# A decoder layer on eight cores: a split first load, projections by tile, rotation by side, and another order in the last stages

## The chip, the cores and the metric

The kernel runs on the 8 cores of one Trainium2 chip. Each core computes one sequence of the batch on its own; the cores exchange nothing. The metric is the device time of the slowest core in microseconds (us), taken as the median of several runs.

## What is computed

x is 8 x 256 x 128; per core 256 tokens of 128 features, in two tiles of 128 tokens. Three residual blocks, each on a layer norm without weights:

```python
def reference(x, ctx, mask, ...):
    x = x + self_attention(layernorm(x))                 # 16 heads of 8, causal
    x = x + cross(layernorm(x), ctx, ctx, mask)          # q from x, k and v from ctx
    x = x + ffn(layernorm(x))                            # silu gate, 128 -> 384 -> 128
...
    # self_attention: qk = x @ qk_w + qk_b; attn = softmax(causal(q k^T / sqrt(8)))
    new_attn = resid_gain * attn + skip_gain * eye - centre_gain * uniform
    out = (new_attn @ v) @ cproj_w
...
    # cross: kan_linear on concat(q, k, v), rope on queries and keys, softmax, kan_linear
    def kan_linear(x, base_w, spline_w, spline_scaler):
        base = silu(x) @ base_w.T
        spline = b_splines(x, grid).reshape(n, -1) @ (spline_w * spline_scaler[..., None]).reshape(o, -1).T
        return base + spline
...
    # ffn: integer weights / 127
    return (silu(x @ wg.T) * (x @ wu.T)) @ wd.T
```

## The kernel before

Each engine has its own list of instructions, written by hand in the order in which it runs them (`nc.Block`, from line 675); semaphores (`Event`, lines 89 to 96) tie the lists together, and an engine that waits holds back all that stands behind in its list. All the data of a core fits on the chip: SyncE issues 25 loads in one row on one queue (lines 681 to 702) and at the end two stores.

GpSimd (lines 709 to 767) scales the spline weights: for each of eight planes it multiplies two chunks of 128 x 384 by the scaler as they land (`scale`, line 726) and adds them (735); keys and values share the context, so their weights sum. Then follow the eight chunks for x, the first of the output weights, and the silu factors of the spline layers (`pool_silu`, lines 531 to 536).

Self-attention: VectorE runs the ten small steps of the first norm for both tiles in turn (`Norm.dve`), TensorE transposes each tile, ScalarE copies it back, and then `project` (927 to 933) makes keys and queries of both tiles in three products of 256 columns. Queries are copied four times, once for each lane (a head modulo 4) with the other lanes set to zero, two lanes by VectorE (1139) and two by ScalarE (785). The causal mask is put in PSUM by a product before the scores add to it (`pe_masks`). A unit is a group of heads of one tile: `pe_scores`, `dve_max` (row maximum), `act_exp`, `pe_turn` (transpose), a copy out by VectorE or ScalarE, `pe_values`. The values of four groups of a tile lie in one PSUM bank; ScalarE copies out the first two groups (`act_values`), and TensorE waits for that before it writes the other two (373, 374).

Cross attention: `Splines` computes eight spline planes and a silu plane of a tile (ScalarE: folds, distances, squares; VectorE: clips, cubes, basis, planes), `kan_qk` (960 to 971) multiplies them in nine steps with the weights, for the query side (n = 0) and the key side (n = 1), into one bank for each tile. `rope_sides` (1151) multiplies a side by sine and cosine, `rotate` (984) turns the sine part, `rope_sum` (1158) adds. After the last step of a tile `kan_done` releases VectorE for both sides. TensorE waits for both cosines of the second tile (1083) before the first scores.

Output layer, third norm and feed-forward layer: `output` (990) takes nine steps for each tile, each behind a `warm_up` (174: a product of zeros of 512 columns that goes nowhere). VectorE finishes the planes of both tiles, runs all ten norm steps of the first tile, adds the second residual, and runs the ten steps of the second (1252 to 1273). `widen` (1000) makes three gate and three up products for a tile, ScalarE's `gate` the silu of all 384 columns, VectorE's `gated` the product, `down` (1010) the last three products.

Of the kernel before, what the change touches and what calls it, by code (L numbers as in the profile page):

```python
# [8 lines left out]
ACT = mybir.ActivationFunctionType  # L9
# [89 lines left out]
def build(nc, a, out):  # L99
    with ExitStack() as ctx:  # L100
# [58 lines left out]
        ld = {n: sem("ld_" + n) for n in ("first", "qk_w", "masks", "attn", "uniform", "ctx", "scaler", "scaler_x", "base",  # L159
# [86 lines left out]
        class Attention:  # L246


            def __init__(self, name, units, sign, score_banks, turn_banks, values_bank, out_banks, flip_places, act_outs, values_free):
                self.units, self.sign = units, sign  # L250
                self.score_banks, self.turn_banks, self.values_bank = score_banks, turn_banks, values_bank
                self.out_banks, self.flip_places = out_banks, flip_places
# [111 lines left out]
            def pe_values(self, pe, t, g):  # L364
# [4 lines left out]
                if g == 0:  # L369
                    await_(pe, self.v_ready, nk - 1)  # L370
                    if t:
                        pe.wait_ge(*self.values_free)
                elif g == HG // 2:
                    await_(pe, self.pv_out, t, 1)
                for kt in range(nk):
                    for l in range(HL):
                        last = nc.tensor.matmul(self.values_bank[l * ROWS:(l + 1) * ROWS, g * P:(g + 1) * P],  # L377
# [3 lines left out]

            def act_values(self, act, t, half):
                groups = slice(half * 2, half * 2 + 2)
                await_(act, self.pv, t, half * 2 + 2)
                nc.scalar.activation(o_group[t][:, groups].rearrange("p g q -> p (g q)"), self.values_bank[:, half * 2 * P:(half + 1) * 2 * P],  # L385
# [217 lines left out]
        norm1 = Norm("norm1", [banks[7], banks[5]])  # L603
        norm2 = Norm("norm2", [banks[6], banks[4]])
# [3 lines left out]
        def by_lanes(t):  # L608
# [3 lines left out]
                                 1.0, [*banks[0:3], banks[6]], banks[3:5], banks[5], [banks[5], banks[3]], [(banks[5], 0), (banks[5], 0)],  # L612
                                 (6, 10), (x2_added.sem, 1))
        cross = CrossAttention("cross", by_lanes(0) + by_lanes(1),
                               -1.0, [banks[5], banks[0], *banks[6:8], banks[1]], banks[3:5], banks[2], [banks[2], banks[0]],
# [23 lines left out]
        q_bank, k_bank = [banks[3], banks[5]], banks[4]  # L639
# [8 lines left out]
        kan_done = event("kan_done")  # L648
# [4 lines left out]
        kan_bank = [banks[0], banks[1]]  # L653
        rot_bank = [[banks[5], banks[7]], [banks[4], banks[0]]]
# [11 lines left out]
        gate_done = event("gate_done")  # L666
        up_done = event("up_done")
        silu_done = event("silu_done")
        h_done = event("h_done")
# [3 lines left out]
        gate_bank, up_bank, down_bank = [banks[4], banks[2]], [banks[1], banks[0]], [banks[7], banks[3]]  # L673

        with nc.Block() as block:
            @block.sync
            def _(sp):
# [3 lines left out]
                sp.dma_start(first[:], a["first"]).then_inc(ld["first"], 16)  # L681
# [88 lines left out]
            def _(act):  # L770
# [5 lines left out]
                def k_out():  # L776
                    act.wait_ge(k_projected, 1)
                    nc.scalar.activation(self_att.k[:].rearrange("p t k -> p (t k)"), k_bank[:, 0:S], ACT.Identity,
                                         bias=bias_k).then_inc(self_att.k_ready.sem, NT)

                def self_q_copies():
                    act.wait_ge(lane_bias_set, 1)
                    act.wait_ge(q_projected, 2)
                    for l in range(HL // 2, HL):
                        nc.scalar.activation(self_att.q[:, l].rearrange("p t q -> p (t q)"), q_bank[1][:, 0:S], ACT.Identity,
                                             bias=lane_bias[:, l:l + 1], scale=col(f"scaled_lane{l}")).then_inc(q_by_act, 1)
# [26 lines left out]
                def gate(t):  # L813
                    await_(act, gate_done, t)
# [515 lines left out]
```

## Time and profile before

| | us |
|---|---|
| median of 3 runs | 109.95 (109.63 to 110.53) |
| the profiled execution | 109.37 |
| span of its cores, first to last instruction | 106.8 to 107.6 (core 0 the slowest) |
| busy on core 0: TensorE, VectorE, ScalarE, GpSimd | 92.9, 78.5, 64.9, 54.1 |

The times of rows are microseconds from the start of the span of one core, core 0 where none is named. PE is TensorE and PEld its weight loads, DVE VectorE, ACT ScalarE, POOL GpSimd, SPq the DMA issues of SyncE. A timeline row reads: start, duration, engine, line, operation, out<-in, shapes, count, and in brackets how long the engine sat idle before and what ended that. A float32 product shows as two instructions.

### The profile page before, as it was taken

To read this page: it belongs to the slowest core of one execution; us is meant where nothing else is said; L and a number is where in the kernel's file an instruction comes from. 1 tells how busy PE (TensorE), PEld (TensorE's weight loads), DVE (VectorE), ACT (ScalarE), POOL (GpSimd) and SP (SyncE) were. 2 spreads that over 40 slices of the span, in tenths; PEclk is the share of its full clock that TensorE was granted. 3 is DMA by queue.
4 is the path that set the end of the run, shared out by engine and by line. 5 is a ranking of instruction groups with operands and counts; after the bars stand their busy time and mean duration, and the time that the engine had idled before them with its cause. 6 is when DMAs were issued, how large, how long until landed. Compare 5 with 4: busy or idle time off the path is not lost.

```text
span 107.6 us, 2558 instructions; the slowest of 8 cores (106.8 to 107.6 us)
## 1 busy us (share of the span) xinstructions
PE 92.9 (86%) x871; PEld 71.2 (66%) x874; DVE 78.5 (73%) x279; ACT 64.9 (60%) x178; POOL 54.1 (50%) x74
## 2 busy tenths in 40 slices
PE   5997997879997869999998699998977799997891
PEld 2244745657774859998997597875664659694590
DVE  1743683948989868979985399969399797888531
ACT  5027996498987336799304065969759959901210
POOL 7141499999999999999500069980000300300000
PEclk9999999999999999999999999999999999999999
DMA  3899999999992000000000000000000000000001
GB/s 73 148 271 230 293 296 338 319 297 320 333 311 109 9 3 6 0 0 0 0 6 0 0 3 0 0 6 0 0 6 0 3 0 6 0 0 0 0 0 49
DMA packets 5436, 9.23 MB, mean 86 GB/s; under 512 B 432, under 2 KB 4528, under 8 KB 5424
## 3 DMA queue, kind: packets, MB, share of 16 engines
q1 hardware_dynamic: 5424, 9.08, 29.3%
q8 instruction: 7, 0.11, 0.4%
q14 instruction: 5, 0.04, 0.1%
HBM read 8.95 MB, written 0.13 MB: 84 GB/s over the span
## 4 chain that ended last, share of the span: by engine, by line
POOL 34%; PE 21%; ACT 13%; DVE 13%; DMA 8%; issue 5%; SPq 3%; POOLq 0%; DVEq 0%; ACTq 0%
POOL spl L726 21%; DMA spl<-in_spline 8%; POOL spl L735 7%; PE bank L968 7%; ACT probs L319 6%; PE bank L297 4%; DVE bank L463 3%; ACT keys L355 3%; PE bank L1006 3%; PE bank L332 2%; ACT ctx_kan_u L507 1%; DVE ctx_kan_planes L576 1%; PE bank L377 1%; DVE ctx_kan_far L567 1%; POOL base L740 1%
## 5 line engine op out<-in xcount | busy, mean ns | idle before, releaser
L726 POOL TENSOR_TENSOR spl<-spl,scaler 128x384 f32<-128x384 f32 x24 | 23.5, 1001 | 4.4 <-DMA spl<-in_spline 4.4
L332 PE MATMUL bank<-first,probs 128*128 128x128 f32 x112 | 18.6, 286 | 2.2 <-ACT keys L355 1.4
L319 ACT ACTIVATE probs<-bank,cross_row_max 128x256 f32<-128x256 f32 x32 | 13.4, 493 | 8.0 <-DVE cross_row_max L463 7.9
L332 PEld LDWEIGHTS bank<-first,probs 128*128 128x128 f32 x112 | 12.5, 141 | 7.3 <-ACT keys L355 2.5
L177 PE MATMUL bank<-idle_in 128*128 128x512 bf16 x45 | 15.5, 429 | 1.3 <-DVE idle_in L1169 1.2
L349 DVE COPY keys<-bank 128x512 f32<-128x512 f32 x18 | 12.3, 688 | 3.8 <-PE bank L332 3.8
L463 DVE CUSTOM_DVE_ANT_0 bank<-bank,mask_q 128x256 f32<-128x256 f32 x32 | 12.5, 459 | 2.8 <-PE bank L297 2.8
L319 ACT ACTIVATE probs<-bank,self_row_max 128x128 f32<-128x128 f32 (+1 forms) x32 | 11.0, 450 | 0.9 <-DVE self_row_max L441 0.9
L441 DVE TENSOR_REDUCE self_row_max<-bank 128x2 f32<-128x512 f32 (+1 forms) x12 | 7.7, 683 | 3.6 <-PE bank L297 3.6
L534 POOL TENSOR_TENSOR ctx_kan_planes<-ctx_kan_planes,cross_o_feat 128x128 f32<-128x128 f32 x2 | 1.0, 510 | 18.3 <-ACT ctx_kan_planes L501 18.3
L968 PE MATMUL bank<-ctx_kan_planes,spl 128*128 128x128 f32 x64 | 8.7, 281 | 0.8 <-DVE ctx_kan_planes L592 0.8
L968 PEld LDWEIGHTS bank<-ctx_kan_planes,spl 128*128 128x128 f32 x64 | 7.7, 192 | 1.4 <-DVE ctx_kan_planes L592 1.0
L237 ACT ACTIVATE norm_xt<-bank 128x128 f32<-128x128 f32 x6 | 1.7, 277 | 11.5 <-PE bank L233 11.4
L735 POOL TENSOR_TENSOR spl<-spl 128x384 f32<-128x384 f32 x8 | 8.0, 1000 | 1.1
L177 PEld LDWEIGHTS bank<-idle_in 128*128 128x128 bf16 x48 | 5.2, 110 | 4.6 <-issue 2.2
L968 PE MATMUL bank<-x_kan_planes,spl 128*128 128x128 f32 x64 | 7.8, 279 | 0.0
L995 PEld LDWEIGHTS bank<-kan_wo,ctx_kan_planes 128*128 128x128 f32 x36 | 6.8, 190 | 1.3 <-issue 0.6
L758 POOL TENSOR_SCALAR cross_q<-q_roped,first 128x128 f32<-128x128 f32 x4 | 2.3, 603 | 10.3 <-DVE q_roped L1161 10.3
L968 PEld LDWEIGHTS bank<-x_kan_planes,spl 128*128 128x128 f32 x64 | 7.4, 192 | 0.2 <-DVE x_kan_planes L592 0.2
L995 PE MATMUL bank<-kan_wo,ctx_kan_planes 128*128 128x128 f32 x36 | 7.0, 276 | 0.2 <-DVE ctx_kan_planes L576 0.2
L355 ACT ACTIVATE keys<-bank 128x512 f32<-128x512 f32 x10 | 6.1, 613 | 0.0
L377 PE MATMUL bank<-keys,cross_v_aug 128*32 128x128 f32 x128 | 4.7, 277 | 1.0 <-ACT o_group L385 1.0
(142 smaller groups left out, 200.6 us busy)
## 6 DMA issues: line engine op xcount, KB each, us to landing
spl<-in_spline SPq DMA_DIRECT2D x12, 384.0 KB, 11.6
out_w<-in_out_w SPq DMA_DIRECT2D x1, 640.0 KB, 14.0
base<-in_base SPq DMA_DIRECT2D x1, 576.0 KB, 14.4
rope_c<-in_rope SPq DMA_DIRECT2D x1, 576.0 KB, 15.8
ffn_i<-in_ffn SPq DMA_DIRECT2D x1, 576.0 KB, 14.7
scaler<-in_scaler SPq DMA_DIRECT2D x1, 384.0 KB, 5.7
uniform<-in_uniform SPq DMA_DIRECT2D x1, 256.0 KB, 9.4
mask_q<-in_mask_q SPq DMA_DIRECT2D x1, 256.0 KB, 13.2
```

What stands on the lines that cost most here:

```text
L177: nc.tensor.matmul(bank[:], idle_in[:, 0:P], idle_in[:], start=start, stop=True, skip_group_check=True)
L319: nc.scalar.activation(probs[u % len(probs)][:, at], self.score_bank(u)[:, at], ACT.Exp, bias=self.row_max[t][:, h:h + 1], scale=self.sign ...
L332: last = nc.tensor.transpose(o[:, c:c + P], probs[u % len(probs)][:, (n * nk + kt) * P:(n * nk + kt + 1) * P], ident)
L349: nc.vector.tensor_copy(dst, src).then_inc(self.out_by_dve, 1)
L355: nc.scalar.activation(dst, src, ACT.Copy).then_inc(self.out_by_act, 1)
L377: last = nc.tensor.matmul(self.values_bank[l * ROWS:(l + 1) * ROWS, g * P:(g + 1) * P], self.v_aug[:, kt, g * HL + l, :], self.keys_of(t, ...
L441: nc.vector.tensor_reduce(self.row_max[t][:, h:h + len(ls)], self.score_bank(u)[:].rearrange("p (n k) -> p n k", n=len(ls)), AX.X, ALU.max ...
L463: nc.vector.tensor_tensor_reduce(o[:, n, :], o[:, n, :], mask_q[:, t], -1.0, -LEAST, ALU.add, ALU.min, self.row_max[t][:, h:h + 1]).then_i ...
L726: nc.gpsimd.tensor_tensor(dst, spl[:, r, c], scaler[:, r], ALU.mult).then_inc(done, 1)
L735: nc.gpsimd.tensor_tensor(kan_w(1, c), kan_w(1, c), spl[:, 2, c], ALU.add).then_inc(kan_w_ready[1], 1)
L968: last = nc.tensor.matmul(o[:, n * P:(n + 1) * P], kan_w(w, c)[:, n * D:(n + 1) * D], source.planes[t][:, c], start=(source is ctx_kan and ...
L995: last = nc.tensor.matmul(out_place[t], out_kan.planes[t][:, c], kan_wo[:, c, :], start=(i == 0), stop=(i == KP - 1), skip_group_check=True)
```

## The change

In the first stage x is loaded by a DMA of its own, and what else `first` held (identity, columns of constants, biases) by a second. 13 warm-ups stand first instead of 10, masks of units 0 and 1 stand between the two transposes, those of 2 and 3 behind two more warm-ups. `project` runs for each tile, for the first with a second product of the queries; VectorE copies three lanes of the first tile and four of the second, ScalarE keys by tile and one lane. The second tile's values of groups 2 and 3 get a bank of their own (`late_bank`) in both attentions. `kan_qk` can run for one side: for the second tile of x the key side is finished first, then the query side in two parts around the key's rotation, and the scores wait for the key's cosine alone; each side of the second tile has a place in a bank of its own. In the output layer the number of warm-ups differs by step (5 and 7 for 9 and 9, then 4 and 3 for 3 and 3); ScalarE squares the first half of the second tile before its second distance and tanh; VectorE adds the first residual before the second tile's first basis and spreads the norm steps among the planes. In the feed-forward layer the second tile goes by thirds.

```diff
-                sp.dma_start(first[:], a["first"]).then_inc(ld["first"], 16)
+                sp.dma_start(first[:, 0:S], a["first"][:, 0:S]).then_inc(ld["x"], 16)
+                sp.dma_start(first[:, S:], a["first"][:, S:]).then_inc(ld["first"], 16)
...
-                elif g == HG // 2:
+                elif g == HG // 2 and t == 0:
                     await_(pe, self.pv_out, t, 1)
...
+            def values_of(self, t, g):
+                return self.late_bank if t and g >= HG // 2 else self.values_bank
...
-                pe.wait_ge(q_by_dve, HL // 2)
-                pe.wait_ge(q_by_act, HL // 2)
+                pe.wait_ge(q_by_dve, HL - 1 + HL * t)
+                pe.wait_ge(q_by_act, 1)
...
-        kan_bank = [banks[0], banks[1]]
-        rot_bank = [[banks[5], banks[7]], [banks[4], banks[0]]]
+        kan_place = [[banks[0][:, 0:P], banks[0][:, P:2 * P]], [banks[4][:, 0:P], banks[1][:, 0:P]]]
+        rot_bank = [[banks[5], banks[7]], [banks[1], banks[0]]]
...
-                for n in range(2):
-                    out_kan.act_fold(act, 1, n)
-                    out_kan.act_distance(act, 1, n)
-                out_kan.act_tanh(act, 1)
+                out_kan.act_fold(act, 1, 0)
+                out_kan.act_distance(act, 1, 0)
+                out_kan.act_fold(act, 1, 1)
                 act.wait_ge(out_kan.masked.sem, 2)
                 out_kan.act_square(act, 1, 0)
+                out_kan.act_distance(act, 1, 1)
+                out_kan.act_tanh(act, 1)
                 act.wait_ge(out_kan.masked.sem, NB - 2)
                 out_kan.act_square(act, 1, 1)
                 bring_silu()
-                for t in range(NT):
-                    norm3.act(act, t)
-                    gate(t)
+                norm3.act(act, 0)
+                gate()
+                norm3.act(act, 1)
+                for f in range(FT):
+                    gate_part(f)
...
-                def project():
+                def project(t):
                     pe.wait_ge(ld["qk_w"], 16)
-                    await_(pe, norm1.out, NT - 1)
+                    await_(pe, norm1.out, t)
+                    xt = norm1.xt[:, t]
+                    last = nc.tensor.matmul(q_place[t], qk_w[:, 0:P], xt, start=True, stop=True)
+                    last.then_inc(q_projected, 1)
+                    last = nc.tensor.matmul(k_place[t], qk_w[:, P:2 * P], xt, start=True, stop=True, skip_group_check=True)
+                    if t == 0:
+                        last = nc.tensor.matmul(last_q_place, qk_w[:, 0:P], xt, start=True, stop=True, skip_group_check=True)
+                    last.then_inc(k_projected, 1)
...
-                warm_up(pe, 10, banks[4])
-                self_att.pe_masks(pe, 0, 1, 2, 3)
+                warm_up(pe, 13, banks[4])
                 pe.wait_ge(ld["first"], 16)
-                for t in range(NT):
-                    norm1.pe(pe, t)
-                warm_up(pe, 2, banks[3])
-                project()
-                warm_up(pe, 3, banks[7])
-                await_(pe, self_att.k_ready, 1)
+                norm1.pe(pe, 0)
+                self_att.pe_masks(pe, 0)
+                norm1.pe(pe, 1)
+                self_att.pe_masks(pe, 1)
+                project(0)
+                project(1)
+                warm_up(pe, 2, banks[2])
+                self_att.pe_masks(pe, 2, 3)
                 self_att.pe_scores(pe, 0, 1, 2, 3)
                 values()
-                warm_up(pe, 2, banks[4])
+                pe.wait_ge(q_by_dve, 2 * HL - 1)
+                await_(pe, self_att.k_ready, 1)
+                warm_up(pe, 2, banks[5])
...
-                kan_qk(x_kan, 0, 1, range(4, 9))
+                kan_qk(x_kan, 0, 1, [4])
+                kan_qk(x_kan, 0, 1, range(5, 9), sides=[1])
+                kan_qk(x_kan, 0, 1, range(5, 7), sides=[0])
                 rotate(1, 1)
+                kan_qk(x_kan, 0, 1, range(7, 9), sides=[0])
                 pe.wait_ge(ld["mask_q"], 16)
-                await_(pe, cos_done, NT - 1)
+                await_(pe, cos_done, NT - 1, 1)
                 cross.pe_scores(pe, 0, 1, 2, 3)
...
                 for t in range(NT):
-                    for i in range(KP):
-                        warm_up(pe, 1, banks[7])
+                    for i, idle in enumerate((1, 0, 1, 0, 0, (1, 3)[t], 0, 2, 0)):
+                        warm_up(pe, idle, banks[4])
                         output(t, range(i, i + 1))
-                    warm_up(pe, 3, banks[7])
+                    warm_up(pe, (4, 3)[t], banks[4])
                 norm3.pe(pe, 0)
...
                 warm_up(pe, 4, banks[7])
                 norm3.pe(pe, 1)
+                await_(pe, h_done, 0)
+                await_(pe, norm3.out, 1)
+                for f in range(FT):
+                    gate_product(1, f)
+                    up_product(1, f)
                 for t in range(NT):
-                    down(t)
+                    for f in range(FT):
+                        down(t, f)
...
-                    for l in range(HL // 2):
-                        nc.vector.tensor_scalar(self_att.q[:, l].rearrange("p t q -> p (t q)"), q_bank[0][:, 0:S], bias_q, col(f"scaled_lane{l}"),
+                    for l in range(HL - 1 + t):
+                        nc.vector.tensor_scalar(self_att.q[:, l, t], q_place[t], bias_q, col(f"scaled_lane{l}"),
                                                 ALU.add, ALU.mult).then_inc(q_by_dve, 1)
...
-                    await_(dve, kan_done, t)
+                    await_(dve, kan_done, t, 2 if t == 0 else 2 - s)
...
+                out_kan.dve_cubes(dve, 1, 0)
+                residual(0, out_done, out_place[0], x3_added)
+                out_kan.dve_basis(dve, 1, 0)
                 out_kan.dve_clip(dve, 1, 1)
-                out_kan.dve_cubes(dve, 1, 0)
-                out_kan.dve_basis(dve, 1, 0)
+                norm3.dve_steps(dve, 0, range(0, 1))
                 out_kan.dve_planes(dve, 1, 0)
-                residual(0, out_done, out_place[0], x3_added)
+                norm3.dve_steps(dve, 0, range(1, 3))
                 out_kan.dve_cubes(dve, 1, 1)
+                norm3.dve_steps(dve, 0, range(3, 5))
                 out_kan.dve_basis(dve, 1, 1)
+                norm3.dve_steps(dve, 0, range(5, 7))
                 out_kan.dve_planes(dve, 1, 1)
-                norm3.dve_steps(dve, 0, range(10))
+                norm3.dve_steps(dve, 0, range(7, 10))
```

## Rows read from the trace of the kernel before

**Rows 1.** The chain that ended last, summed by line (the page's part 4).
```profile
POOL spl L726 21%; DMA spl<-in_spline 8%; POOL spl L735 7%; PE bank L968 7%; ACT probs L319 6%; PE bank L297 4%; DVE bank L463 3%; ACT keys L355 3%; PE bank L1006 3%; PE bank L332 2%; ACT ctx_kan_u L507 1%; DVE ctx_kan_planes L576 1%; PE bank L377 1%; DVE ctx_kan_far L567 1%; POOL base L740 1%
```

**Rows 2.** That chain in order of time: start us, us, what.
```profile
3.51 0.43 SPq L679
...
3.99 8.62 DMA spl<-in_spline
...
12.68 1.01 POOL spl L726
```

**Rows 3.** Timeline: GpSimd of core 3, VectorE of core 3, of core 0.
```profile
11.84 0.99 POOL L726 TENSOR_TENSOR spl<-spl,scaler 128x384 f32<-128x384 f32 x1 [0.16 <-DMA spl<-in_spline]
...
60.86 0.43 DVE L463 CUSTOM_DVE_ANT_0 bank<-bank,mask_q 128x256 f32<-128x256 f32 x1 [1.35 <-PE bank L297]
...
61.76 0.43 DVE L463 CUSTOM_DVE_ANT_0 bank<-bank,mask_q 128x256 f32<-128x256 f32 x1 [1.35 <-PE bank L297]
```

**Rows 4.** Timeline, weight loads of TensorE.
```profile
50.67 0.52 PEld L968 LDWEIGHTS bank<-ctx_kan_planes,base 128*128 128x128 f32 x4 [0.26 <-POOL ctx_kan_planes L536]
```

**Rows 5.** Stretches; the last three columns: granted clock, DMA share, GB/s.
```profile
4.00:5.00 1.00, 1.00 (x4) 0.29 (x2) 1.00 (x10) 0.00 (x0) 0.00 (x0) 1.00 0.49 64
...
5.00:12.50 7.50, 6.58 (x55) 3.88 (x55) 3.47 (x13) 4.13 (x11) 2.13 (x4) 1.00 1.00 259
```

**Rows 6.** Timeline, TensorE: the first scores of self-attention.
```profile
10.40 1.17 PE L297 MATMUL bank<-self_k,self_q 32*128 32x128 f32 x32 [0.73 <-ACT self_q L785]
```

**Rows 7.** Timeline, TensorE: the kernel's first warm-ups.
```profile
1.17 4.21 PE L177 MATMUL bank<-idle_in 128*128 128x512 bf16 x10 [1.17 <-DVE idle_in L1169]
```

**Rows 8.** TensorE's values in the timeline; then two pieces of the chain.
```profile
85.47 1.08 PE L377 MATMUL bank<-keys,cross_v_aug 128*32 128x128 f32 x32 [0.59 <-ACT o_group L385]
...
87.22 0.42 DVE ctx_kan_planes L576
...
87.65 0.17 DVE rsum L399
```

**Rows 9.** Timeline of the rotation, three engines.
```profile
56.28 0.88 DVE L592 SCALAR_TENSOR_TENSOR x_kan_planes<-norm_xt,bank 128x128 f32<-128x128 f32 x4
...
56.63 2.04 PE L968 MATMUL bank<-x_kan_planes,spl 128*128 128x128 f32 x16
...
57.60 1.28 ACT L801 ACTIVATE cross_q<-q_roped,first 128x128 f32<-128x128 f32 x4 [5.09 <-DVE q_roped L1161]
...
58.79 0.29 DVE L1155 TENSOR_TENSOR qk_sin<-bank,rope_c 128x128 f32<-128x128 f32 x1 [1.23 <-PE bank L968]
...
59.72 0.29 DVE L1161 TENSOR_TENSOR cross_k<-bank,qk_cos 128x128 f32<-128x128 f32 x1 [0.45 <-PE bank L987]
...
60.51 1.15 PE L297 MATMUL bank<-cross_k,cross_q 32*128 32x256 f32 x16 [0.82 <-DVE qk_cos L1156]
```

**Rows 10.** Timeline of the output layer and the third norm.
```profile
90.72 0.51 ACT L513 ACTIVATE ctx_kan_u<-ctx_kan_u,first 128x256 f32<-128x256 f32 x1
...
92.04 0.42 DVE L567 SCALAR_TENSOR_TENSOR ctx_kan_far<-bank,ctx_kan_far 128x256 f32<-128x256 f32 x1 [0.28 <-ACT bank L528]
...
94.96 0.42 DVE L576 TENSOR_TENSOR ctx_kan_planes<-bank,ctx_kan_far 128x256 f32<-128x256 f32 x1
...
98.20 0.14 PEld L233 LDWEIGHTS bank<-first,norm_xn 128*128 128x128 f32 x1 [0.62 <-DVE norm_xn L220]
```

**Rows 11.** Timeline, TensorE: warm-ups ahead of the third norm's first transpose.
```profile
97.27 0.81 PE L177 MATMUL bank<-idle_in 128*128 128x512 bf16 x3
```

**Rows 12.** Timeline of the feed-forward layer.
```profile
101.27 0.27 PE L233 MATMUL bank<-first,norm_xn 128*128 128x128 f32 x1
...
102.00 1.58 PE L1006 MATMUL bank<-norm_xt,ffn_w 128*128 128x128 f32 x12 [0.46 <-ACT norm_xt L237]
...
104.29 0.74 PEld L1013 LDWEIGHTS bank<-ffn_w,spl 128*128 128x128 f32 x6 [0.24 <-DVE spl L1166]
```

**Rows 13.** The stretch of the output layer, columns as in rows 5.
```profile
88.20:98.20 10.00, 9.66 (x60) 7.75 (x61) 8.43 (x33) 5.45 (x14) 1.02 (x2) 1.00 0.01 2
```

More of the change, by code:

```diff
@@ L157, in build @@
         ffn_w = sb("ffn_w", [P, 3, FT * P])
-        ld = {n: sem("ld_" + n) for n in ("first", "qk_w", "masks", "attn", "uniform", "ctx", "scaler", "scaler_x", "base",
+        ld = {n: sem("ld_" + n) for n in ("x", "first", "qk_w", "masks", "attn", "uniform", "ctx", "scaler", "scaler_x", "base",
                                           "rope", "mask_q", "out", "ffn")}
@@ L647, in build @@
         q_roped = sb("q_roped", [P, NT, P])
-        kan_done = event("kan_done")
+        kan_done = event("kan_done", 2)
         sin_done = event("sin_done", 2)
@@ L998, in output @@
                             last.then_inc(out_done.sem, 1)
-                def widen(n, t):
-                    pe.wait_ge(ffn_ready, 1)
-                    await_(pe, norm3.out, t)
-                    bank, done = ((gate_bank[t], gate_done), (up_bank[t], up_done))[n]
-                    for f in range(FT):
-                        last = nc.tensor.matmul(bank[:, f * P:(f + 1) * P], ffn_w[:, n, f * P:(f + 1) * P], norm3.xt[:, t],
-                                                start=True, stop=True)
-                    last.then_inc(done.sem, 1)
@@ L1010, in down, with gate_product @@
-                def down(t):
-                    await_(pe, h_done, t)
-                    for f in range(FT):
-                        last = nc.tensor.matmul(down_bank[t][:, 0:D], h[t][:, f, :], ffn_w[:, 2, f * P:(f + 1) * P],
-                                                start=(f == 0), stop=(f == FT - 1))
-                    last.then_inc(down_done.sem, 1)
+                def gate_product(t, f):
+                    nc.tensor.matmul(gate_place[t][f], ffn_w[:, 0, f * P:(f + 1) * P], norm3.xt[:, t], start=True, stop=True,
+                                     skip_group_check=True).then_inc(gate_done.sem, 1)
@@ new lines, in up_product, with down @@
+                def up_product(t, f):
+                    nc.tensor.matmul(up_place[t][f], ffn_w[:, 1, f * P:(f + 1) * P], norm3.xt[:, t], start=True, stop=True,
+                                     skip_group_check=True).then_inc(up_done.sem, 1)
+                def down(t, f):
+                    await_(pe, h_done, t, f + 1)
+                    last = nc.tensor.matmul(down_bank[t][:, 0:D], h[t][:, f, :], ffn_w[:, 2, f * P:(f + 1) * P],
+                                            start=(f == 0), stop=(f == FT - 1))
+                    if f == FT - 1:
+                        last.then_inc(down_done.sem, 1)
```

122 lines of the change are left out of this document (66 added, 56 removed).

## The prediction

> **What bounds the kernel now.** I read the chain of waits first, summed by line and then in order of time, and then laid the same stretch of two cores side by side. The sum gives line 726, GpSimd's scaling of the spline weights, 21% of the span, and line 735, the sums of the same weights, another 7% [rows 1]. In order of time the chain is seven DMA issues, a transfer of 8.62 us, and then GpSimd from 12.68 on [rows 2], until TensorE waits for its last silu factor at 50.67. That this is the bound, and not merely a busy engine, shows in two cores: on core 3 the second scaling starts 0.84 earlier than on core 0 (11.84 against 12.68), and the first row maximum of cross attention, 49 us later, comes 0.90 earlier (60.86 against 61.76) [rows 3]. So a microsecond at the start of GpSimd's chain is a microsecond at the end. At 50.67 TensorE waited only 0.26 for GpSimd [rows 4]: if everything else before 50 us came earlier nothing would be won, and if self-attention came over 0.26 late it would begin to cost.
>
> After that the time runs through four places: the rotation of the second tile's keys and queries (to 61.8), cross attention (to 88), the output layer with the third norm (to 98.2), and the feed-forward layer.
>
> **The change part by part.**
>
> *x in a transfer of its own.* SyncE issues one DMA more, ahead of all others. An issue takes 0.43, and with the gap behind it 0.48 from 3.51 to 3.99 [rows 2]. qk_w, masks, attn_w, ctx, scaler and every spline chunk are issued that much later; SyncE does nothing else then, so nothing hides it. How far it moves the landing of the second chunk the trace does not show. Lower bound 0: at 4 to 5 us the DMA engines are only half busy and move 64 GB/s, so the lost time might come out of slack. Upper bound 0.48: from 5 to 12.5 us they are full (share 1.00, 259 GB/s), so what is lost before that is not caught up [rows 5]. I take +0.40, close to the issue row, because the queue is full long before the chunk lands. GpSimd starts that much later, and by rows 3 so does all that follows. The wait of GpSimd's lane_bias for the second half of the transfer is hidden: its next step waits for attn_w anyway.
> The Trainium skill's "DMA: Bandwidth & Descriptors" (Issuing engines are not separate DMA queues) says that the time a sequencer takes to start a DMA is usually small relative to the DMA itself. By that the added issue would cost about nothing and the sum below would be 0.40 lower; no row here has tried it.
>
> *q and k by tile, 13 warm-ups first, masks between the transposes.* The first scores start at 10.40, where TensorE waited 0.73 for ScalarE's copies of q [rows 6]. Now the first tile needs three half-width copies of VectorE and two of ScalarE (k and one lane), and two products less ahead of it, and I expect its scores near 8.7. The second tile's four copies stand ahead of VectorE's first maximum, but end while TensorE is at the scores. The cover of all this is GpSimd's chain, so I count 0. Were it a loss, it is by the three added warm-ups at 0.42 (ten take 4.21 [rows 7]), 1.26, of which 0.26 is slack: +1.0 at worst.
>
> *Values of the second tile in a bank of their own.* This removes a wait of TensorE for ScalarE, 0.59 at 85.47 in cross attention; the one in self-attention is hidden by GpSimd. In cross attention the next step is VectorE's divide, and the chain reaches it through VectorE itself: its spline basis runs from 87.22 to 87.64 and the reciprocal follows at 87.65 [rows 8]. So 0; without that cover 0.59.
>
> *The rotation by side.* Today the last eight products of the second tile (16 instructions in 2.04, the last of them some 0.28, so 0.118 apart) end at 58.67, and VectorE starts qk_sin at 58.79. Then come a rotation, cross_k at 59.72, another qk_sin and qk_cos, and at 60.51 the scores, which waited for that last qk_cos [rows 9]. Now the key side comes first: eight instructions from 56.63 end by 57.73. qk_sin runs 57.85 to 58.14; the rotation follows, by today's distances, at 58.29 (two query-side products fit in between) and cross_k at 58.78 to 59.07. The last two query-side products are issued by 58.99; the scores can start at 59.18. The planes are there: VectorE's four end at 57.16 (56.28 + 0.88), TensorE needs the last at 57.34. So are the queries: ScalarE's four copies, 1.28 from 57.60, end at 58.88. The gain is 60.51 - 59.18 = 1.33. The least is 0.41, if only the wait for the last qk_cos falls away (scores at 60.10, 0.09 after cross_k); the most 1.5, since the planes come just ahead. The second rotation, VectorE's next sum and GpSimd's copies of the second tile's queries hang on the same scores and move with them.
>
> *The output layer and the third norm.* ScalarE squares the second tile's first half before the second distance and the tanh, so at 90.72 and not 0.61 later, and VectorE's cubes start at 91.43 instead of 92.04. From there to the end of its last basis VectorE took 3.34 (92.04 to 95.38) [rows 10]. It now has the second clip (some 0.4) and five norm steps (some 0.95 packed) inside this stretch; in turn the gaps between dependent instructions, some 0.4, are filled: 4.3, so 95.75. The first residual, moved ahead of this basis, makes VectorE wait for the first tile's output; TensorE has that by 91.4, with five warm-ups for nine, before the cubes end. The last planes and norm steps 7 to 9 end near 97.2, where the normed tile came just before 98.20. But TensorE does not follow that far. A warm-up costs 0.215 (three in 0.81, of which the last 0.38) [rows 11], a step of the output layer two instructions of 0.118. After the last basis come 0.12 of latency, four steps and 2 + 3 warm-ups: 0.12 + 0.94 + 1.08 = 2.14. So the first tile's transpose starts at 97.89 instead of 98.20: gain 0.31, not VectorE's 0.95. The second transpose stood behind six products and four warm-ups without a wait of its own (101.27) [rows 12]; these stay, so it moves by the same 0.31. Bounds: 0, if VectorE's gaps don't fill, and 0.95.
>
> *The feed-forward layer.* The second tile's products start at X (102.00 before) and the last three products at X + 2.29 (104.29), after one gate of ScalarE and one multiplication of VectorE over all 384 columns [rows 12]. By thirds, both end their last third near X + 2.05. But TensorE then has its 12 + 12 instructions back to back: at 0.112 to 0.118 the last starts 2.6 to 2.7 after the first, where it started 2.29 + 0.55 = 2.84 after before. Gain 0.2, between 0.1 and 0.3, not the 0.8 that the thirds suggest. The new wait for the first tile's product, ahead of all second products, is over a microsecond earlier.
>
> Sum: +0.40 - 1.33 - 0.31 - 0.20 = -1.44. The profiled execution took 109.37 (span 107.6 and 1.8 around it), giving 107.9. It stands 0.58 under the median of the three runs, 109.95; from there the sum is 108.5. The result will be a median, so I say 108.4.
>
> **The rivals.**
> *The issue is free.* For: the half-idle engines at 4 to 5 us. Against: the full queue after. Then the sum is -1.84: 108.0.
> *Another wait takes the rotation's place, and the tail gives nothing.* For: planes and key side meet within 0.2 us, and VectorE's steps may not pack. Against: nothing else that the scores need is later than cross_k. With 0.41 alone, +0.40 - 0.41 - 0.20 = -0.2; with half the gain of the sum, -0.7: 109.2 to 109.7, say 109.4.
> *TensorE's clock falls in the tail: slower than before.* Place: 88 to 98 us, where 24 warm-ups stand among the steps and 19 will, with longer waits for VectorE between them. Now the granted clock reads 1.00 there [rows 13], and a warm-up takes 0.215, the pace of 2.4 GHz; the first ten of the kernel took 0.42 each, that of 1.2 [rows 7]. Price: the chain from 98.2 holds two groups of products (1.58 each), four warm-ups (0.86) and the last six instructions (0.7), about 4.1 without their tails, and this doubles: 108.4 + 4.1 = 112.5. It decides once the clock is down for 1.5 us of that work, all that the rest has won. Against it: waits of 0.82 and 0.59 [rows 8, 9] left it alone.
> The skill's "TensorE: Matmul & The Clock Gate" (What's actually happening) says that the throttled state is the default and that activity releases it. By that rule fewer idle matmuls speak for this rival; the trace of before has no such stretch with fewer.
>
> **How the numbers follow.** Forecast 0.55, free issue 0.15, another wait 0.24, clock 0.06. The likeliest one's own range is 107.8 to 109.0. Range 107.3 to 109.5: the low end is the free issue with 0.7 more of VectorE's gain in the tail, the high end the second rival near its middle; some 0.15 stays outside, the clock included. A measurement of this kernel can tell about 1% from no change (108.85 and 111.05). Faster 0.70: 0.48 of the forecast, the free issue, and 0.07 where the second rival's waits cost half; same 0.24; slower 0.06.
>
> **What would show it.** Right: one more issue, and GpSimd's second scaling about 0.4 later; earlier scores of self-attention that lead to nothing by 50 us; the time from GpSimd's last silu factor to the first cross row maximum shorter by 1.3; a transpose of the third norm that stands behind warm-ups and not behind the normed tile; the last products back to back. Wrong: scaling that starts no later; cross scores that wait for planes or for ScalarE; a granted clock under 1.00 after 88 us; a second half of cross attention shortened by the bank.

## The result and the profile after

The changed kernel takes 108.37 us (median of 20 runs, 107.59 to 109.81), the kernel before 109.91 beside it: ratio 0.9838, 95% interval 0.981 to 0.9866, so 1.3% to 1.9% faster. The forecast was 108.4. The profiled execution took 108.2, its cores 104.7 to 106.4 (106.8 to 107.6 before). Runs in which a whole die ran at a lower clock are left out of every count below.

The page of the changed kernel (core 3, the slowest) shows two things first: the granted clock in 40 slices, and the chain by engine:

```profile
PEclk9999999999999995799999999999999999999999
...
PE 35%; POOL 23%; ACT 13%; DVE 10%; DMA 8%; issue 4%; SPq 3%; POOLq 0%; DVEq 0%; ACTq 0%
```

GpSimd's lines headed the chain before [rows 1], with 34% of it to TensorE's 21%; now GpSimd holds 23% and TensorE 35%, and in two slices the clock reads 5 and 7. The chain in order of time shows where one hands over to the other:

```profile
3.97 0.43 SPq L687
4.45 8.33 DMA spl<-in_spline
12.84 1.01 POOL spl L735
...
37.63 0.99 POOL spl L744
38.76 0.68 PE bank L985 x4
...
41.90 2.70 PE bank L985 x16
```

The start is that of [rows 2], one issue later: the same chunk's issue ends at 4.40 and not at 3.94. But from 38.76 this core's chain is TensorE's, and its clock is why. The stretches (the third column from the end is the granted clock):

```profile
39.00:40.00 1.00, 1.00 (x10) 0.89 (x9) 0.00 (x0) 0.41 (x2) 1.00 (x2) 1.00 0.03 8
40.00:41.00 1.00, 1.00 (x6) 1.00 (x7) 0.13 (x1) 0.45 (x2) 1.00 (x2) 0.64 0.00 0
41.00:42.00 1.00, 1.00 (x7) 1.00 (x6) 0.90 (x5) 0.06 (x1) 1.00 (x2) 0.50 0.00 0
42.00:43.00 1.00, 1.00 (x7) 1.00 (x7) 0.93 (x5) 0.89 (x3) 1.00 (x2) 0.50 0.06 16
43.00:44.00 1.00, 1.00 (x8) 1.00 (x8) 0.96 (x5) 0.94 (x3) 1.00 (x2) 0.65 0.00 0
44.00:45.00 1.00, 1.00 (x12) 1.00 (x10) 0.96 (x5) 0.97 (x4) 1.00 (x2) 1.00 0.00 0
```

0.50 is the level of 1.2 GHz, 1.00 that of 2.4. Before it fell, TensorE had waited 1.95 for GpSimd; then 16 instructions that take 1.95 at full clock took 2.91 (timeline of core 3, and of core 2, whose clock stayed up):

```profile
36.20 0.61 PE L985 MATMUL bank<-ctx_kan_planes,spl 128*128 128x128 f32 x4
38.76 0.68 PE L985 MATMUL bank<-ctx_kan_planes,spl 128*128 128x128 f32 x4 [1.95 <-POOL spl L744]
...
41.70 2.91 PE L985 MATMUL bank<-ctx_kan_planes,spl 128*128 128x128 f32 x16
...
61.20 0.43 DVE L467 CUSTOM_DVE_ANT_0 bank<-bank,mask_q 128x256 f32<-128x256 f32 x1 [0.68 <-PE bank L298]
```

```profile
39.98 1.95 PE L985 MATMUL bank<-ctx_kan_planes,spl 128*128 128x128 f32 x16
```

In this execution the clock fell so on cores 3 and 7, and at 14 to 20, here without a cost, on cores 0, 1 and 5; in the profile of before on none. So I read the steps of the prediction on core 2, whose clock stayed up. The rotation there:

```profile
49.73 0.52 PEld L985 LDWEIGHTS bank<-ctx_kan_planes,base 128*128 128x128 f32 x4 [0.25 <-POOL ctx_kan_planes L540]
...
55.34 0.88 DVE L596 SCALAR_TENSOR_TENSOR x_kan_planes<-norm_xt,bank 128x128 f32<-128x128 f32 x4
...
56.66 1.28 ACT L808 ACTIVATE cross_q<-q_roped,first 128x128 f32<-128x128 f32 x4 [5.10 <-DVE q_roped L1190]
...
56.95 0.29 DVE L1184 TENSOR_TENSOR qk_sin<-bank,rope_c 128x128 f32<-128x128 f32 x1 [0.33 <-PE bank L985]
...
57.88 0.29 DVE L1190 TENSOR_TENSOR cross_k<-bank,qk_cos 128x128 f32<-128x128 f32 x1 [0.45 <-PE bank L1004]
...
58.32 1.15 PE L298 MATMUL bank<-cross_k,cross_q 32*128 32x256 f32 x16
...
59.57 0.43 DVE L467 CUSTOM_DVE_ANT_0 bank<-bank,mask_q 128x256 f32<-128x256 f32 x1 [0.68 <-PE bank L298]
```

From VectorE's planes to the scores it is 2.98 (58.32 - 55.34) where it was 4.23 [rows 9]; from the last silu factor to the first cross row maximum 9.84 (59.57 - 49.73) where it was 11.09 (61.76 - 50.67) [rows 3, 4]. Gain 1.25. Counted from the end of GpSimd's factor, some 0.05 ahead of TensorE's row, it is 9.89 to 9.90 and 11.13 to 11.14 on the cores that TensorE does not keep waiting; the sections below count so. The tail of core 2, and behind it that of before, core 0:

```profile
85.39 0.25 DVE L403 RECIPROCAL rsum<-bank 128x16 f32<-128x16 f32 x1
...
94.61 0.35 DVE L220 TENSOR_SCALAR norm_xn<-first,norm_v 128x128 f32<-128x128 f32 x1
...
95.10 0.81 PE L177 MATMUL bank<-idle_in 128*128 128x512 bf16 x3
95.75 0.27 PE L233 MATMUL bank<-first,norm_xn 128*128 128x128 f32 x1
...
98.76 0.27 PE L233 MATMUL bank<-first,norm_xn 128*128 128x128 f32 x1
99.49 0.46 PE L1018 MATMUL bank<-norm_xt,ffn_w 128*128 128x128 f32 x2 [0.46 <-ACT norm_xt L237]
...
100.90 1.50 PE L1027 MATMUL bank<-ffn_w,spl 128*128 128x128 f32 x12
...
102.51 0.29 DVE L1177 TENSOR_TENSOR first<-first,bank 128x128 f32<-128x128 f32 x1 [0.45 <-PE bank L1027]
```

```profile
87.56 0.25 DVE L399 RECIPROCAL rsum<-bank 128x16 f32<-128x16 f32 x1
...
97.80 0.35 DVE L220 TENSOR_SCALAR norm_xn<-first,norm_v 128x128 f32<-128x128 f32 x1
...
103.41 1.81 PE L1013 MATMUL bank<-ffn_w,spl 128*128 128x128 f32 x12
...
105.33 0.29 DVE L1148 TENSOR_TENSOR first<-first,bank 128x128 f32<-128x128 f32 x1 [0.76 <-PE bank L1013]
```

In the changed kernel the normed tile is ready at 94.96, but the transpose stands behind three warm-ups until 95.75. The 12 last products follow at once.

### The profile page after: what moved, and what is told of

The parts are those of the page before. It is cut to its first block, busy times and chain, and to the rows that moved or that the text cites. A ratio compares the mean times of both kernels' runs of the same rounds, so it can differ in the third digit from the quotient of the medians.

```text
span 106.4 us, 2572 instructions; the slowest of 8 cores (104.7 to 106.4 us)
## 1 busy us (share of the span) xinstructions
PE 92.4 (87%) x873; PEld 71.3 (67%) x873; DVE 79.1 (74%) x286; ACT 64.8 (61%) x180; POOL 53.9 (51%) x74
## 4 chain that ended last, share of the span: by engine, by line
PE 35%; POOL 23%; ACT 13%; DVE 10%; DMA 8%; issue 4%; SPq 3%; POOLq 0%; DVEq 0%; ACTq 0%
POOL spl L735 14%; PE bank L985 14%; DMA spl<-in_spline 8%; POOL spl L744 8%; ACT probs L320 6%; PE bank L996 5%; PE bank L298 4%; DVE bank L467 3%; ACT keys L356 3%; PE bank L177 2%; PE bank L1018 2%; PE bank L333 2%; ACT ctx_kan_u L511 1%; PE bank L1027 1%; PE bank L1022 1%
## 5 line engine op out<-in xcount | busy, mean ns | idle before, releaser
L177 PE MATMUL bank<-idle_in 128*128 128x512 bf16 x43 | 14.0, 447 | 1.2 <-DVE idle_in L1203 1.2
L985 PE MATMUL bank<-ctx_kan_planes,spl 128*128 128x128 f32 x64 | 9.5, 301 | 2.0 <-POOL spl L744 2.0
L985 PEld LDWEIGHTS bank<-ctx_kan_planes,spl 128*128 128x128 f32 x64 | 8.7, 214 | 2.5 <-DVE ctx_kan_planes L596 2.1
L1012 PEld LDWEIGHTS bank<-kan_wo,ctx_kan_planes 128*128 128x128 f32 x36 | 4.9, 191 | 2.5 <-issue 2.3
L1012 PE MATMUL bank<-kan_wo,ctx_kan_planes 128*128 128x128 f32 x36 | 5.6, 282 | 0.7 <-DVE ctx_kan_planes L580 0.7
L378 PE MATMUL bank<-keys,self_v_aug 128*32 128x128 f32 x96 | 3.9, 277 | 1.8 <-DVE keys L350 1.1
## 6 DMA issues: line engine op xcount, KB each, us to landing
spl<-in_spline SPq DMA_DIRECT2D x12, 384.0 KB, 11.3
uniform<-in_uniform SPq DMA_DIRECT2D x1, 256.0 KB, 10.1
```

The costliest lines, as they stand in the source:

```text
L177: nc.tensor.matmul(bank[:], idle_in[:, 0:P], idle_in[:], start=start, stop=True, skip_group_check=True)
L985: last = nc.tensor.matmul(kan_place[t][n], kan_w(w, c)[:, n * D:(n + 1) * D], source.planes[t][:, c], start=(source is ctx_kan and i == 0 ...
L1012: last = nc.tensor.matmul(out_place[t], out_kan.planes[t][:, c], kan_wo[:, c, :], start=(i == 0), stop=(i == KP - 1), skip_group_check=True)
```

## The experiments

The figures for starts below are those of GpSimd's first sum of weights, one scaling (1.0) and its gap behind the second scaling.

**The price of an issue.** One transfer in place of two in the changed kernel; two in place of one in the kernel before; and five in the changed kernel.

```diff
 # e3_one_first, in the changed kernel
-                sp.dma_start(first[:, 0:S], a["first"][:, 0:S]).then_inc(ld["x"], 16)
-                sp.dma_start(first[:, S:], a["first"][:, S:]).then_inc(ld["first"], 16)
+                sp.dma_start(first[:], a["first"]).then_inc(ld["first"], 16)
 # e5_split_only: the reverse, in the kernel before
 # e10_issues, in the changed kernel
-                sp.dma_start(first[:, S:], a["first"][:, S:]).then_inc(ld["first"], 16)
+                for c0, c1 in ((S, S + 32), (S + 32, S + 64), (S + 64, S + 96), (S + 96, S + P + NCOL + 2)):
+                    sp.dma_start(first[:, c0:c1], a["first"][:, c0:c1]).then_inc(ld["first"], 16)
```

> The changed kernel with one first transfer again, all else kept. Theory: the added issue moves GpSimd's second scaling by 0.25 to 0.4 (mean over the cores 12.5 us with it, 12.2 before); without it the mean is back at 12.2 and the ratio lower by 0.003. Rival (the issue is free, what was seen is scatter): mean stays near 12.5, ratio 0.984. The first row maximum of self-attention should be up to 0.2 us later, which costs nothing.

> The kernel before, with nothing changed but the first transfer, now two as in the change. My term: one issue more, +0.40, so GpSimd's second scaling 0.40 later and the time 0.40 longer (ratio 1.0036, bounds 0 to 0.48). The rival (the issue is free): no later start, ratio 1.000. The kernels run so far speak for a smaller price than mine: their second scalings start at 13.36, 13.48 and 13.48 with one transfer (means over the cores) and at 13.63, 13.75 and 13.71 with two, so about 0.26, ratio 1.0024.

> The changed kernel with the second of the first two transfers cut into four by columns: three issues more ahead of all spline chunks, the same bytes. By my term, 0.40 for each: GpSimd's second scaling 1.2 later (13.7 becomes 14.9) and the time 1.2 longer, ratio to before 0.995. By the price seen in the split alone (0.47 for one): 1.4, ratio 0.997. If an issue is free: 13.7 and 0.984.

Measured: e3 108.1, ratio to before 0.9763 (0.972 to 0.9805), under the changed kernel by 0.75% with intervals that nearly touch; e5 110.47, 1.0043 (1.002 to 1.0067), that is +0.47 (0.22 to 0.74); e10 109.08, 0.9947 (0.9921 to 0.9974), that is 1.09% or 1.20 above the changed kernel (0.6 to 1.8 by the two intervals), 0.40 for each issue. The starts (means over the cores): with one transfer 13.36, 13.48, 13.48, 13.22, 13.37 and 13.16 in six kernels (13.34); with two 13.63, 13.75, 13.71, 13.60, 13.74 and 13.96 in six (13.73); with five 14.69. SyncE's queue and GpSimd in e10, core 0:

```profile
1.15 1.84 SPq L691 DMA_DIRECT2D first<-in_first  x4
...
5.42 1.46 SPq L687 DMA_DIRECT2D spl<-in_spline  x3
...
13.69 1.00 POOL L736 TENSOR_TENSOR spl<-spl,scaler 128x384 f32<-128x384 f32 x1 [0.43 <-DMA spl<-in_spline]
14.83 1.00 POOL L745 TENSOR_TENSOR spl<-spl 128x384 f32<-128x384 f32 x1
```

An issue takes 0.47 on the queue (four in 1.84 and a gap). Of that 0.32 to 0.39 comes out at the first sum, and 0.40 to 0.47 at the end. The half-idle engines of [rows 5] give little or nothing back.

**Early q and k.** The change's first stage alone, in the kernel before with its one transfer; and the changed kernel with the start of before.

```diff
 # e11_early_only, in the kernel before
-                def project():
...
+                def project(t):
...
-                warm_up(pe, 10, banks[4])
-                self_att.pe_masks(pe, 0, 1, 2, 3)
+                warm_up(pe, 13, banks[4])
...
 # e1_old_start: the reverse, in the changed kernel
```

> The kernel before with the change's first stage alone (projections and copies of q and k by tile, 13 warm-ups, masks between the transposes), in one first transfer. By my term 0: first row maximum of self-attention about 1.3 earlier, the time from GpSimd's second scaling to its last silu factor still 36.7 to 36.8, ratio 1.000. If the wait that it opens at 37 lets the clock fall on some cores: 0.1 to 0.4 more on the slowest core, ratio 1.001 to 1.004. If the earlier self-attention were worth something: ratio under 0.997.

> The changed kernel with the start of the kernel before: one first transfer, both tiles projected together, 10 warm-ups. Theory A (the earlier self-attention makes TensorE wait for GpSimd's weights near 37 us, and its clock falls then): no core shows a granted clock below 0.99 before 100 us, the first row maximum of cross attention comes on every core 9.9 us after GpSimd's last silu factor of the context, and the runs scatter as little as those of the kernel before (0.4 us). Ratio 0.983 (the measured gains of rotation, third norm and feed-forward layer, 1.24 + 0.33 + 0.31 = 1.88 of 109.9). Theory B (the falls come from the fewer warm-ups or from the chip, whatever the start): half of the cores still at 0.984, and runs above 109 remain; ratio 0.984 or more.

Measured: e11 109.81, 0.9987 (0.9966 to 1.0009); e1 108.8, 0.9824 (0.9781 to 0.9868). The first row maximum of e11 comes at 10.1 to 10.8 (11.3 to 11.9 before), and from the start of the first sum to the end of the last silu factor it still takes 36.7 to 36.9 on every core (36.7 to 36.8 before, on all but one). So on these cores the early queries win nothing, as said: all of it waits for GpSimd. On core 0 the longer wait brought the fall (2.36 for GpSimd, then the clock down from 40.8 to 44.2), and from the factor to the row maximum it took 11.79, not 11.13.

The whole time of e11 cannot show that, though. Its tail has the instructions of the kernel before, and yet VectorE starts the last residual 0.46 after the last product ends, on all eight cores, where it is 0.11 in every other kernel (core 2; above it was 105.33 - 105.22):

```profile
102.39 1.81 PE L1017 MATMUL bank<-ffn_w,spl 128*128 128x128 f32 x12
...
104.66 0.29 DVE L1155 TENSOR_TENSOR first<-first,bank 128x128 f32<-128x128 f32 x1 [1.12 <-PE bank L1017]
```

From the second transpose to the end e11 takes 6.77 to 7.10, before 6.30 to 6.34: 0.63 more in the means, with a cause that stays open. Without these 0.63 the ratio would be near 0.993, an estimate. And e1 and e3 differ in this stage alone, and e3 is the lower by 0.67 (by the ratios, whose intervals overlap). How an earlier start can pay shows in e1: on core 2 the masks came late, their products took 1.89 (1.03 on core 1), and the first row maximum came at 13.83 (11.5 to 12.2 on the others); TensorE reached the last silu product 1.53 after GpSimd's factor, and the core took 106.9.

```profile
6.37 1.89 PE L432 MATMUL bank<-masks 128*128 128x512 bf16 x4 [0.75 <-DMA masks<-in_masks]
...
13.83 2.48 DVE L445 TENSOR_REDUCE self_row_max<-bank 128x4 f32<-128x512 f32 x4 [1.93 <-PE bank L298]
```

So with the old start a late core has no more than the 0.26 of [rows 4] to lose. In e1 no core's clock fell between 36 and 45, but neither of its theories came whole: one core had a fall at 17 to 21, the row maximum came 10.16 and 11.10 after the factor on two cores and 9.89 to 9.90 on six, and the runs scatter from 107.81 to 109.55.

**The rotation.** The old order and waits in the changed kernel.

```diff
-                kan_qk(x_kan, 0, 1, [4])
-                kan_qk(x_kan, 0, 1, range(5, 9), sides=[1])
-                kan_qk(x_kan, 0, 1, range(5, 7), sides=[0])
+                kan_qk(x_kan, 0, 1, range(4, 9))
                 rotate(1, 1)
-                kan_qk(x_kan, 0, 1, range(7, 9), sides=[0])
...
-                await_(pe, cos_done, NT - 1, 1)
+                await_(pe, cos_done, NT - 1)
```

> The changed kernel with the order and the waits of the kernel before for the second tile's rotation (both sides of each step together, all nine steps before the key's rotation, scores behind both cosines). By my term the whole gain from the last silu factor to the first cross row maximum is lost: 9.9 becomes 11.1 to 11.2, and the time is 1.24 to 1.33 above the changed kernel's, ratio to before 0.995 to 0.996. The rival (another wait would stand there): 9.9 becomes 10.3 at most, ratio under 0.988.

Measured: 109.89, 0.9987 (0.9953 to 1.002): 1.6 above the changed kernel by the ratios (1.0 to 2.3 by the two intervals, which hold 1.25). On the cores whose clock stayed up in the middle, 11.13 to 11.14 again from the end of the silu factor to the row maximum (core 0, after a fall at 14 to 21, 11.39). The two waits of [rows 9] are back (core 2, beside core 2 above):

```profile
58.03 0.29 DVE L1181 TENSOR_TENSOR qk_sin<-bank,rope_c 128x128 f32<-128x128 f32 x1 [1.22 <-PE bank L985]
...
59.75 1.15 PE L298 MATMUL bank<-cross_k,cross_q 32*128 32x256 f32 x16 [0.83 <-DVE qk_cos L1182]
```

**The bank for the second tile's values.**

```diff
-                elif g == HG // 2 and t == 0:
+                elif g == HG // 2:
...
-                return self.late_bank if t and g >= HG // 2 else self.values_bank
+                return self.values_bank
```

> The changed kernel without the second bank for the values of the second tile, in both attentions. By my term 0: the time from the first cross row maximum to the second divide stays at 25.8, and the ratio is the changed kernel's, 0.984. If the wait of 0.59 had been on the path: 26.4, ratio 0.989.

Measured: 108.13, 0.984 (0.98 to 0.9881). On core 1 TensorE's wait is back, which the changed kernel does not have (its core 2 below, all 64 instructions in one row), yet the reciprocal comes 25.83 after the first row maximum (60.19), as in both kernels:

```profile
83.92 1.08 PE L378 MATMUL bank<-keys,cross_v_aug 128*32 128x128 f32 x32 [0.59 <-ACT o_group L389]
...
86.02 0.25 DVE L403 RECIPROCAL rsum<-bank 128x16 f32<-128x16 f32 x1
```

```profile
81.61 1.95 PE L378 MATMUL bank<-keys,cross_v_aug 128*32 128x128 f32 x64
```

**The warm-ups of the tail.** Five fewer behind the second tile's last basis, three fewer before the second transpose.

```diff
-                    for i, idle in enumerate((1, 0, 1, 0, 0, (1, 3)[t], 0, 2, 0)):
+                    for i, idle in enumerate((1, 0, 1, 0, 0, (1, 3)[t], 0, (2, 0)[t], 0)):
...
-                    warm_up(pe, (4, 3)[t], banks[4])
+                    warm_up(pe, (4, 0)[t], banks[4])
...
-                warm_up(pe, 4, banks[7])
+                warm_up(pe, 1, banks[7])
```

> The changed kernel with fewer warm-ups in the tail: none instead of 2 and 3 behind the second tile's last basis, 1 instead of 4 ahead of the third norm's second transpose. Theory (TensorE's own warm-ups hold the transposes back): both transposes follow the normed tile directly, the first 0.5 earlier, the second 0.9; ratio 0.975 to 0.977. Rival (clock): the granted clock falls in the tail and the kernel is slower by up to 4 us. Rival (VectorE is the bound anyway): no gain, 0.984.

Measured: 107.66, 0.9719 (0.9676 to 0.9761). From the divide to the first transpose 9.63 to 9.64 (10.36 to 10.37 in the changed kernel), from there to the second 2.56 to 2.57 (3.01): 1.17 won in all, the work of VectorE unchanged. Core 3 of this kernel, and its granted clock from 88 to 98:

```profile
95.43 0.34 DVE L220 TENSOR_SCALAR norm_xn<-first,norm_v 128x128 f32<-128x128 f32 x1
...
95.83 0.33 PE L233 MATMUL bank<-first,norm_xn 128*128 128x128 f32 x1 [0.17 <-DVE norm_xn L220]
```

```profile
88.00:98.00 10.00, 8.66 (x58) 6.18 (x57) 8.67 (x39) 5.45 (x14) 0.91 (x2) 1.00 0.01 2
```

Now the transpose waits for the normed tile. So the warm-ups held the gain of the reordered norm, and the clock did not need them there.

**The fall of the clock in the middle.** Eight products of zeros in the wait at 36 (e2); and, with one first transfer and the tail's fewer warm-ups, useful products in the wait instead (e9).

```diff
 # e2_fill
-                kan_qk(ctx_kan, 1, 0, range(7, 9))
+                kan_qk(ctx_kan, 1, 0, [7])
+                warm_up(pe, 8, banks[5])
+                kan_qk(ctx_kan, 1, 0, [8])
                 self_att.pe_flip(pe, 1)
 # e9_best_reorder: step 8 behind this transpose instead
                 norm2.pe(pe, 0)
+                kan_qk(ctx_kan, 1, 0, [8])
```

> The changed kernel with 8 warm-ups (1.7 us) at the place where TensorE waits up to 1.95 us for GpSimd's last sum of weights. Theory A: no core falls below full clock between 36 and 46 us, the falls at 14 to 19 us stay and cost nothing, no run above 108.8, ratio 0.981 to 0.983. Theory B: falls between 36 and 46 us as before, the same scatter up to 109.8. If the wait itself were what counts and not the clock, nothing changes, since the warm-ups end before the weights come on the cores that wait long.

> The changed kernel with one first transfer and the fewer warm-ups in the tail, and in the middle no products of zeros: the silu step of the first context tile (four products) is done after the first tile's transpose of the second norm, so that TensorE need not wait at 37. If the falls of the clock come of that wait: no granted clock under 0.97 between 36 and 45 on any core, and the time of the kernel with all three, ratio 0.974. If they come of the earlier start itself: one to three cores with a fall there, and 0.2 to 0.4 more.

Measured: e2 108.37, 0.9813 (0.9776 to 0.9849), an interval that overlaps the changed kernel's; e9 107.0, 0.9697 (0.9651 to 0.9744). In e2 the wait is 0.64 at most, and the clock stays up from 36 to 45 on all eight cores (core 4):

```profile
36.26 1.89 PE L177 MATMUL bank<-idle_in 128*128 128x512 bf16 x8
38.79 0.68 PE L985 MATMUL bank<-ctx_kan_planes,spl 128*128 128x128 f32 x4 [0.64 <-POOL spl L744]
```

In e9 it stays up there too, but the wait has only moved: TensorE, now ahead of GpSimd, waits for its silu factors, 2.13 on core 0, and then the clock falls at 50 to 55 (one execution, cores 0 and 4). There TensorE has no time to catch up: from the factor to the row maximum these two took 10.89 and 11.19, the others 9.89 to 10.15. My expectation named only the first wait.

```profile
50.39 1.22 PE L984 MATMUL bank<-ctx_kan_planes,base 128*128 128x128 f32 x4 [2.13 <-POOL ctx_kan_planes L540]
```

In the profiles of six kernels with the change's start and no filling (48 cores) the clock fell on 14 cores between 38 and 45. All 14 are among the 24 cores whose TensorE had waited 1.85 to 2.46 for GpSimd just before; none of the 24 with a shorter wait fell. With the filling, none of 16.

The falls at 14 to 20 are another matter: with the change's start 21 of 80 profiled cores had one, and from the factor to the row maximum 12 of them took what is usual and 9 some 0.2 to 0.3 more. With the old start core 3 of e5 had one (16.6 to 20.0); TensorE came 1.55 after the factor, and the row maximum 12.37 after it and not 11.13. That is the longest core of its execution.

Over all runs, the share of cores whose mean granted clock is under 0.99 (a fall anywhere):

| | share |
|---|---|
| before, in the three groups of runs beside the experiments | 0.25 to 0.33 |
| start of before (e1, e5) | 0.31, 0.29 |
| start of the change (after, e4, e6, e7, e10) | 0.62 to 0.67 |
| start of the change, with one transfer (e3, e11) | 0.46, 0.42 |
| with the reordered step (e9) | 0.52 |
| with the filling (e2, e8) | 0.42, 0.27 |

**All three together:** one transfer, the tail's fewer warm-ups, the filling.

> The changed kernel with one first transfer, the fewer warm-ups in the tail and the eight products of zeros in the middle, all three together. If each keeps what it showed alone: 0.26 from the issue, 1.17 from the tail, and no fall of the clock between 36 and 45 on any core; 1.4 to 1.7 under the changed kernel, ratio to before 0.968 to 0.972. If the tail's fewer warm-ups let the clock fall between 88 and 98: a granted clock under 0.97 there, and a ratio over 0.98.

Measured: 107.06, 0.9738 (0.9699 to 0.9777), faster than both kernels; its cores 103.5 to 104.8, no fall between 36 and 45 nor between 88 and 98. That is a little less than expected, and within the interval of the tail alone: of the three, this run shows only the tail's gain in the time.

## Why the prediction came out

**The bound.** Right on a core that is not late otherwise: a microsecond at GpSimd's start is one at the end. Three issues more moved the first sum by 1.06 and the time by 1.20.

**The issue, +0.40.** Right: +0.47 and 3 x 0.40 in the time, 0.32 to 0.39 in the starts. The intervals leave no room for a free issue. The Trainium skill's "DMA: Bandwidth & Descriptors" (Issuing engines are not separate DMA queues), by which the time to start a DMA is usually small relative to the DMA itself, agrees with the lengths here (0.47 against 8.33) and still misleads: 0.40 or more for each came through.

**Early q and k, 0, and the bank, 0.** The bank is right (e7). For q and k the reason holds on a core that is not late (e11), but a 0 in the time of the slowest core is not shown: e11's tail hides some 0.6, and e3 against e1 speaks for a gain of about that size. The prediction named the slack of 0.26 and did not ask how often a core is later than that; cores 2 of e1 and 3 of e5 were, by over a microsecond. The bound of +1.0 at worst did not come; what the earlier start did bring is the wait in the middle, below.

**The rotation, -1.33.** Right in its mechanism, 1.25 in size. From the planes to the scores I said 2.90, it is 2.98. The rival of another wait found none: the planes end at 56.22, well ahead of qk_sin, and ScalarE's queries at 57.94, before the scores.

**The third norm, -0.31.** Right, and for the reason given. VectorE's normed tile comes 9.57 after the divide (94.96 - 85.39) where before its step began at 10.24 and ended near 10.6, so about 1.0 was there; 0.28 came through at the first transpose, and 0.06 more between the two (3.01 for 3.07). e4 frees the rest.

**The feed-forward layer, -0.20.** Too small by 0.11, just over its bound of 0.3. The products are back to back as said (12 starts in 1.41, then 12 more), 2.64 from the first to the last start. What was off is the kernel before: there the last start, 0.275 ahead of 105.22, came 2.95 after the first (102.00) and not 2.84. The residual follows the last product by 0.11 in both.

**The sum, -1.44.** By these sizes it is +0.40 - 1.25 - 0.34 - 0.31 = -1.50. Measured -1.54 by the medians, -1.78 by the ratio, whose interval is -2.09 to -1.47. So the sizes read on one core lie at the interval's edge; a gain of the early start on late cores would be one reason, not shown. That the forecast meets the median within 0.03 is luck: it was set between two sums (107.9 and 108.5), the runs scatter by 2.2, and what the falls of the clock cost was in no term.

**The clock, the rival that ends slower.** Its place was wrong. It expected the fall between 88 and 98; there the clock reads 1.00, even with the fewer warm-ups of e4. It falls in the middle, in a wait that I counted as slack: self-attention comes about 1.3 earlier, nothing needs it, and TensorE stands still. I had compared only waits of under 1 us, and asked of the earlier scores only what they win. The price is small because GpSimd's chain leaves TensorE time until 50 to catch up: on core 3 from the silu factor to the row maximum it took 10.55 (0.65 lost), on core 7 10.15 (0.25). On the two cores of e9, where the fall came at 50, 0.95 and 1.25 were lost. What the falls cost in the median the runs don't settle: e2 removes them and its interval overlaps. That they go with the wait is shown by e2; why 10 of the 24 cores with such a wait kept the clock is open, and so is what brings the falls at 14 to 20. The Trainium skill's "TensorE: Matmul & The Clock Gate" (What's actually happening) says that activity releases the throttle. The trace agrees in sense: the falls in the middle follow idle time, and fewer warm-ups in a stretch that has other work brought none (88 to 98 in e4, e8 and e9).

## What to carry to other kernels

When a stage off the path is made faster, ask where its engine will then stand still, and whether that idle time costs something by itself (here the clock of the next stretch). Ask too whether the slowest core is on that path: slack that an ordinary core does not need can be what a late one lacks. Where idle products stand in an engine's list, count them as work: what a reordering wins on the engine before them stops at them. And a DMA issue ahead of a full queue that starts the chain is paid at the end.

## What was not expected of the hardware

A core's granted clock can halve for some microseconds of a kernel whose TensorE is 87% busy, on some cores of an execution and not on others, in the kernel before too (a quarter to a third of its cores over the runs, though none in the profile shown). The slowest core is often one with a mean clock under 0.99: in 44 of 55 runs of the kernel before, where such cores take 0.67 to 0.88 more than the others of their runs, and in 16 of the changed kernel's 20, where more cores have one and they take 0.27 more. Whether the fall makes them long, or what came late ahead of it, these counts do not tell.

Landings scatter between cores of one execution: in e1 the base weights came so late on core 0 that GpSimd waited 1.01 for them until 25.22, and that core took 107.0, core 2 with its late masks 106.9, the six others 105.1 to 105.5.
